# Old score products in rooms of their own, their sums behind the norm, and another order of the first transfers

## The chip, the cores and the metric

The kernel runs on one core of one Trainium2 chip. The metric is the device time of one execution in microseconds (us), as the median of several runs. Engines are named as the profile names them: PE (TensorE's matmuls; PEld its weight loads), DVE (VectorE), ACT (ScalarE), POOL (GpSimd) and SP (the sync engine, which here does nothing but wait and issue transfers).

## What is computed

Input `w` is four batches of 512 tokens with 128 channels. Two residual steps follow each other:

- Step 0: `x = x + attn0(norm(x)) * silu(ffn0(norm(x)))`. `attn0` has 16 heads of 8 channels over the 512 tokens of a batch, with relative positions: the score of query i and key j is `(q_i + u)·k_j + (q_i + v)·r_(shifted)`, where the second product is computed against 1023 sinusoidal positions and shifted row by row. `ffn0` is a gated feed-forward of width 384 with integer weights.
- Step 1: `x = x + attn1(norm(x)) * silu(moe(norm(x)))`. `attn1` takes the four batches as its sequence: for each token place there are 4 x 4 scores per head (so sixteen score blocks, one for each pair of batches n and m), a softmax over them, and a projection. `moe` has 8 experts, of which each token uses two.

## The kernel before, in words

**Main loop.** There are 64 pairs (4 batches x 16 heads), written out as n = 0..63, and each has four query tiles i = 0..3. For each pair the position products ("raw", `raw`, line 1370) are made four pairs ahead (`AHEAD = 4`): PE writes five chunks into PSUM, ACT (line 749) and DVE (line 1008) copy them into one of two rooms `raw_sb`, SP stores them as one "strip" in HBM in two halves (`store_window`, line 427) and loads them back with rows that each begin one place earlier (`load_window`, line 438) into one of three rooms `bd_rooms`; this round trip is the relative shift. Then `scores` (PE, line 1424), `add_scores` with the row maximum (DVE, line 1028), `shift` (POOL, line 581), a transpose (PE, 1434), the exponentials (ACT, 763), the product with the values (PE, 1446) and every second pair a turn back of the outputs (`collect`, PE, line 1490; copied out by DVE's `outputs`, line 1035). A raw chunk can be copied out only when the strip two pairs earlier has left its room (`window_out`).

**What rides in the loop.** The q, k and v of batch b+1 are made during batch b. They are split in three bf16 parts on ACT (lines 683, 685, 690) and DVE (961, 964, 970), stored to HBM by SP (`store_part`, line 390) and loaded for two pairs at a time (`load_qv`, line 401, for the raw products; `load_quk`, lines 414 and 416, for the scores). The room of a part is used again two parts later, so ACT's `part1(5)`, which comes in pair 3, waits until the store of part 3 has landed. The feed-forward, and step 1's projection and experts for the batch before, are also spread over the loop.

**The lead-in.** SP issues everything in a fixed, written order (lines 441 to 461): the position table's first four heads and the parts of batch 0, then strips, the other heads of the position table (`store_rp`, five transfers; `load_rp`), and the loads for later pairs. All of SP's transfers go through one queue. PE runs the raw products of pairs 0 to 3 first; the loop then begins with the raw products of pair 4, which need `load_rp(1)` and `load_qv(2)`.

**The end.** The last four tiles leave POOL room for the first four of nine "old" score products of step 1 (`old_dots`, line 617, its multiply at line 338): block products q of batch n times k of batch m for the three batches whose q and k are ready. DVE sums each over the channels of a head (`old_sums`, line 1147). The nine products use two rooms in turn, so from the third on POOL waits until the sum of the product two before it is done (`dots_sum`). After the loop POOL does `expert_sum(2, 3)` (lines 608 to 611) and products 4 to 8. DVE meanwhile finishes step 0 of the last batch: `over`, `divided`, `gated_out`, `added` (lines 1208, 1213, 1219, 1225) first for the heads 0 to 13, then, after `outputs(31)`, for the last two, then mean and variance (1067, 1074), a semaphore `x2_ready`, ACT's square root (781), the norm's factors (1081, 1082) and the normed tiles (ACT 881, DVE 1246). PE turns them, and computes the router's logits (1644) and q, k, v (1648); DVE then makes the router's choice (from line 1094), the last score blocks (from 1258), the softmax, the values and the results, and SP stores the output.

The written order on SP is the one part of the program that the change touches in the lead-in:

```python
            load_qv(1)
            store_window(0)
            load_quk(0)
            store_rp(1, AHEAD, H)
            store_window(1)
            load_rp(1, AHEAD, 2 * AHEAD)
            load_window(0)
            store_window(2)
            load_qv(2)
            load_window(1)
            store_window(3)
            load_qv(3)
            sp.dma_start(wo1, Wo.rearrange("e h d -> h e d")).then_inc(in_w1, 16)
            load_quk(1)
```

Of the kernel before, what the change touches and what calls it, by code (L numbers as in the profile page):

```python
# [9 lines left out]
AX = mybir.AxisListType  # L10
# [6 lines left out]
NB, L, D = 4, 512, 128  # L17
H, DH = 16, 8
TPB = L // P
# [15 lines left out]
AHEAD = 4  # L35
# [52 lines left out]
def build(nc, w, Wq, Wk, Wv, Wr, u_bias, v_bias, w_gate, w_up, w_down,  # L88
          Wqkv, bqkv, Wproj, bproj, Wr1, Wi, Wo, c_small, c_place, out):
    ctx = ExitStack()  # L90
    with ctx:
# [47 lines left out]
        wo1 = second_v[:, 0:E_CNT * D].rearrange("p (e c) -> p e c", e=E_CNT)  # L139
# [3 lines left out]
        work = sb("work", [P, 7680])  # L143

        def area(at, *shape):
# [11 lines left out]
        bd_rooms = [arena[:, 2 * RAWC:2 * RAWC + TPB * L], arena[:, 2 * RAWC + TPB * L:2 * RAWC + 2 * TPB * L],  # L157
                    turned_w_room]
# [7 lines left out]
        def B(i):  # L166
            return bank[i // 2][:, i % 2, :]

        in_x = [sem(f"in_x{i}") for i in range(2)]
        in_wr, in_place, in_w0, in_wint, in_w1, in_small, in_bias, in_b1 = (  # L170
            sem(n) for n in ("in_wr", "in_place", "in_w0", "in_wint", "in_w1", "in_small", "in_bias", "in_b1"))
        block = ctx.enter_context(nc.Block())

        S = {}
# [132 lines left out]

        l1_st = qkv_st[:, :, :].rearrange("p t c -> p (t c)")
        late_lo = l1_st[:, 1536:1536 + TPB * E_CNT].rearrange("p (t e) -> p t e", t=TPB)
        dot_rooms = [work[:, 4608:4608 + L], l1_st[:, 1024:1024 + L]]  # L310
        OLD = (NB - 1) * (NB - 1)
        IN_HEADS = 4
        FIRST_OLD = TPB * PAIRS - TPB - 2
# [17 lines left out]
        def old_slot(n, i):  # L331

            return TPB * n + i - FIRST_OLD

        def old_product(eng, p):

            n, m = divmod(p, NB - 1)
            return eng.tensor_tensor(dot_rooms[p % 2].rearrange("p (i c) -> p i c", i=TPB), l1[:, n, :, 0:D],
                                     l1[:, m, :, D:2 * D], ALU.mult)

        def value_product(eng, i, n):
# [12 lines left out]
        def _(sp):  # L354
# [15 lines left out]
            def store_rp(k, lo, hi):  # L370

                for s in range(SLOTS):
                    sp.dma_start(rp_parts[s, :, lo:hi].rearrange("d h n -> h d n"),
                                 rp_split[lo * DH:hi * DH, s % SPLITS, :]).then_inc(rp_out[k], 16)

            def load_rp(k, lo, hi):

                sp.wait_ge(rp_out[min(k, 1)], 16 * SLOTS)
                for r in range(SPLITS):
                    rows = slice(r * SPLITS * DH, (r + 1) * SPLITS * DH)  # L380
                    sp.dma_start(rp_st[rows, lo:hi, :].rearrange("a h n -> a (h n)"),
                                 rp_parts[r:r + SPLITS, :, lo:hi].rearrange("s d h n -> (s d) (h n)")).then_inc(ld_rp[k], 16)
# [9 lines left out]
            def load_qv(g):  # L392

                b, h = divmod(GROUP * g, H)
                if h == 0:
                    after_parts(sp, 3 * b)
                if g >= 2:
                    sp.wait_ge(S["raw_done"], CHUNKS * GROUP * (g - 1))
                for r in range(SPLITS):
                    rows = slice(r * SPLITS * DH, (r + 1) * SPLITS * DH)  # L400
                    sp.dma_start(qv_st[rows, g % 2, :, 0:L],  # L401
                                 qv_parts[b, h:h + GROUP].rearrange("h s d n -> (s d) h n")).then_inc(ld_qv[g % 2], 16)

            def load_quk(g):

                b, h = divmod(GROUP * g, H)
                if h == 0:
                    after_parts(sp, 3 * b + 1)
                    after_parts(sp, 3 * b + 2)
                if g >= 2:  # L410
                    sp.wait_ge(S["scored"], TPB * GROUP * (g - 1))
                for r in range(SPLITS):
                    rows = slice(r * SPLITS * DH, (r + 1) * SPLITS * DH)
                    sp.dma_start(qu_st[rows, g % 2],
                                 qu_parts[b, h:h + GROUP].rearrange("h s d n -> (s d) h n")).then_inc(ld_quk[g % 2], 16)
                    sp.dma_start(k_st[rows, g % 2],
                                 k_parts[b, h:h + GROUP, r:r + SPLITS].rearrange("h s d n -> (s d) h n")).then_inc(ld_quk[g % 2], 16)

            def store_window(n):

                for half in range(2):
                    for c in ((0, 1, 2), (3, 4))[half]:
                        after_raw_out(sp, CHUNKS * n + c)
                    if n >= AHEAD and half == 0:
                        sp.wait_ge(window_in[(n - AHEAD) % BD_RING], 16 * ((n - AHEAD) // BD_RING + 1))
                    cols = slice(half * RAWC // 2, (half + 1) * RAWC // 2)
                    sp.dma_start(windows[n % AHEAD, :, cols], raw_sb[:, n % 2, cols]).then_inc(window_out[n % 2][half], 16)
# [18 lines left out]
            store_part(1)  # L446
            store_part(2)
            load_qv(1)
            store_window(0)
            load_quk(0)  # L450
            store_rp(1, AHEAD, H)
            store_window(1)
            load_rp(1, AHEAD, 2 * AHEAD)
            load_window(0)
            store_window(2)
            load_qv(2)
            load_window(1)
            store_window(3)
            load_qv(3)
            sp.dma_start(wo1, Wo.rearrange("e h d -> h e d")).then_inc(in_w1, 16)  # L460
            load_quk(1)
            def store_l1(b):

# [41 lines left out]
        def _(pool):  # L505
# [97 lines left out]
            def expert_sum(b, i):  # L603

                k = TPB * b + i
                tmp = gated[:, :]
                pool.wait_ge(S["gated"], k + 1)
                done(pool.tensor_tensor(tmp[:, 0:2 * D], tmp[:, 0:2 * D], tmp[:, 2 * D:4 * D], ALU.add))
                done(pool.tensor_tensor(tmp[:, 0:D], tmp[:, 0:D], tmp[:, D:2 * D], ALU.add))
                pool.wait_ge(S["moe_own"], k + 1)  # L610
                pool.tensor_tensor(moe[:, k, :], moe[:, k, :], tmp[:, 0:D], ALU.add).then_inc(S["moe_part"], 1)

            def old_dots(p):

                if p == 0:
                    pool.wait_ge(S["l1_in"], 16)
                if p >= 2:
                    pool.wait_ge(S["dots_sum"], p - 1)
                old_product(pool, p).then_inc(S["dots_old"], 1)

            for n in range(PAIRS):
                b, at = l1_step(n)
                for i in range(TPB):
# [22 lines left out]
                    if 0 <= old_slot(n, i) < IN_HEADS:  # L646
                        old_dots(old_slot(n, i))

            expert_sum(NB - 2, TPB - 1)
            for p in range(IN_HEADS, OLD):  # L650
                old_dots(p)

        @block.scalar
        def _(act):
# [157 lines left out]
            def moe_tanh(b):  # L812

                if b < NB - 1:
                    act.wait_ge(S["moe_part"], TPB * b + TPB)
                    src = batch(moe, b)
                else:
                    act.wait_ge(S["late_sum"], TPB)
                    src = B(SUM3).rearrange("p (t c) -> p t c", t=TPB)
                act.activation(th_moe(b), src, ACT.Tanh, scale=0.5).then_inc(S["gth"], 1)  # L820
# [51 lines left out]
            output_out(PAIRS - 1)  # L872

            last = NB - 1
            moe_tanh(last - 1)
            deviations(last)

            for i in range(2):
# [9 lines left out]
            for i in range(TPB):  # L888
                act.wait_ge(S["qkvd"], TPB * last + i + 1)
                act.activation(l1[:, last, i, :], B(QKV3[i])[:, 0:3 * D], ACT.Copy).then_inc(S["qkvb"], 1)  # L890

            def late_experts(i):

# [27 lines left out]
        def _(dve):  # L921
# [212 lines left out]
            def moe_gate(b):  # L1134

                dve.wait_ge(S["gth"], b + 1)
                m = batch(moe, b)
                dve.scalar_tensor_tensor(out=m, in0=th_moe(b), scalar=1.0,
                                         in1=m if b < NB - 1 else B(SUM3).rearrange("p (t c) -> p t c", t=TPB),
                                         op0=ALU.add, op1=ALU.mult)\  # L1140
                    .then_inc(S["moe_gated"], 1)

            def old_sums(p):

                n, m = divmod(p, NB - 1)
                dve.wait_ge(S["dots_old"], p + 1)
                dve.tensor_reduce(sc[:, n, m, :], dot_rooms[p % 2].rearrange("p (a d) -> p a d", d=DH), AX.X, ALU.add)\
                    .then_inc(S["dots_sum"], 1)

            for n in range(PAIRS):  # L1150
# [78 lines left out]
            d = divided(0, early, d)  # L1229
            d = gated_out(0, early, d)  # L1230
            d = added(0, early, d)
            old_sums(IN_HEADS)
            old_sums(IN_HEADS + 1)
            outputs(PAIRS // 2 - 1)
            d = over(early, H)
            d = divided(early, H, d)
# [6 lines left out]
            for i in range(2, TPB):  # L1243
# [1 line left out]
                dve.wait_ge(S["offset"], NB)  # L1245
                dve.tensor_scalar(xn[:, t, :], x[:, t, :], rstd[:, t:t + 1], offset[:, t:t + 1],
                                  ALU.mult, ALU.add).then_inc(S["xn3_v"], 1)
            moe_gate(last - 1)
            for p in range(IN_HEADS + 2, OLD):
                old_sums(p)  # L1250
            ranked = router_max(last)
            router_gate(last, ranked)
# [15 lines left out]
            link(dve.tensor_tensor(top, two[:, :, 0], two[:, :, 1], ALU.max))  # L1268
            dve.tensor_tensor(sc, sc, top.unsqueeze(2).to_broadcast([P, NB, NB, TPB * H]), ALU.subtract).then_inc(S["pmax"], 1)

            dve.wait_ge(S["pexp"], 1)
            link(dve.tensor_tensor(two, sc[:, :, 0:2], sc[:, :, 2:4], ALU.add))
            link(dve.tensor_tensor(total, two[:, :, 0], two[:, :, 1], ALU.add))
# [445 lines left out]
```

## Time and profile before

| what | us |
|---|---|
| median of 3 runs | 620.02 (619.56 to 622.64) |
| the profiled execution's own time | 622.67 |
| its span in the trace | 620.9 |
| PE busy / PEld busy | 495.4 / 316.8 |
| DVE busy / ACT busy / POOL busy | 388.5 / 345.2 / 256.8 |
| bytes moved by DMA | 185.17 MB, mean 298 GB/s |

Busy times are sums over the whole span of 620.9 us. The profiled execution has 1.77 us outside the span (622.67 - 620.9) and is 2.65 us above the median. Times of rows below count from the span's start.

### The profile page before, as it was taken

The page shows a single profiled execution, that of the slowest core. Times are in us where ns is not written, and L with a number is a line of the kernel's source. Part 1 is how long each engine was busy: PE and PEld are TensorE (multiplying, and loading weights), DVE is VectorE, ACT ScalarE, POOL GpSimd, SP SyncE. Part 2 cuts the span into 40 slices and gives each one's busy share as a digit, 9 for nine tenths or more (in the row PEclk, how much of TensorE's full clock was granted, in tenths as well). Part 3 has the DMA queues.
Part 4 walks back from the last instruction along what each step waited for, and adds up shares of the span by engine and source line. Part 5 has one row for each costly group of instructions (what it writes and reads, how often), then busy time and mean ns, then how long its engine had stood idle before and what let it go on. Part 6 is the DMA issues. An engine that isn't in the chain of part 4 may idle for free.

```text
span 620.9 us, 10745 instructions
## 1 busy us (share of the span) xinstructions
PE 495.4 (80%) x3333; PEld 316.8 (51%) x3333; DVE 388.5 (63%) x980; ACT 345.2 (56%) x675; POOL 256.8 (41%) x372
## 2 busy tenths in 40 slices
PE   3452868889868788998888799888897998884975
PEld 1211545566545456655555466554654765442563
DVE  2541655665556575686667655866784567567896
ACT  3531654655655565765666656565776665344520
POOL 2801424434435443434545434355554444485000
PEclk9755787989989889999999899999997999896975
DMA  7689989999998999999999999999999999910002
GB/s 200 182 277 338 294 283 358 325 353 348 351 335 319 325 374 328 369 368 381 351 355 350 352 339 333 347 372 363 356 335 372 347 332 386 393 68 1 1 0 68
DMA packets 87819, 185.17 MB, mean 298 GB/s; under 512 B 8252, under 2 KB 37436, under 8 KB 87420
## 3 DMA queue, kind: packets, MB, share of 16 engines
q1 hardware_dynamic: 86148, 183.01, 84.4%
q10 hardware_dynamic: 1520, 1.22, 0.7%
q8 instruction: 27, 0.44, 0.3%
q0 software_dynamic: 96, 0.26, 0.2%
q14 instruction: 28, 0.23, 0.1%
HBM read 90.09 MB, written 94.37 MB: 297 GB/s over the span
## 4 chain that ended last, share of the span: by engine, by line
PE 40%; DMA 19%; DVE 15%; ACT 8%; issue 7%; SPq 7%; POOL 3%; ACTq 0%; DVEq 0%; POOLq 0%
DMA windows<-work 12%; PE bank L1434 9%; PE bank L1370 7%; PE bank L1446 6%; PE bank L1424 4%; PE bank L1490 4%; PE bank L1516 3%; ACT work L749 3%; DMA qv_st<-qv_parts 2%; DVE work L1028 2%; DVE xn L1128 2%; DMA qv_parts<-qkv_st 2%; PE bank L1402 2%; DVE arena L343 2%; SPq L401 2%
## 5 line engine op out<-in xcount | busy, mean ns | idle before, releaser
L581 POOL TENSOR_SCALAR work<-work,s_max 128x512 f32<-128x512 f32 x256 | 183.7, 718 | 275.3 <-DVE s_max L1028 274.6
L763 ACT ACTIVATE arena<-bank 128x512 f32<-128x512 f32 x256 | 152.3, 607 | 104.4 <-PE bank L1434 103.8
L749 ACT ACTIVATE work<-bank 128x512 f32<-128x512 f32 x192 | 114.5, 598 | 109.8 <-PE bank L1370 69.2
L1028 DVE CUSTOM_DVE_ANT_0 work<-bank,arena 128x512 f32<-128x512 f32 x172 | 117.7, 685 | 77.7 <-PE bank L1424 75.2
L1434 PE MATMUL bank<-small,work 128*128 128x128 f32 x1024 | 160.3, 280 | 2.9 <-POOL work L581 1.6
L1434 PEld LDWEIGHTS bank<-small,work 128*128 128x128 f32 x1024 | 131.1, 145 | 48.2 <-issue 20.8
L1370 PE MATMUL bank<-rp_st,qv_st 72*128 72x128 bf16 (+2 forms) x768 | 122.1, 270 | 38.8 <-DMA qv_st<-qv_parts 16.0
L1008 DVE COPY work<-bank 128x512 f32<-128x512 f32 x128 | 88.2, 689 | 59.6 <-PE bank L1370 58.6
L1370 PEld LDWEIGHTS bank<-rp_st,qv_st 72*128 72x128 bf16 x768 | 63.1, 105 | 106.9 <-issue 53.2
L1424 PE MATMUL bank<-k_st,qu_st 72*128 72x512 bf16 x256 | 100.1, 391 | 1.9 <-DVE s_max L1028 1.9
L1028 DVE CUSTOM_DVE_ANT_0 work<-bank,w_nat 128x512 f32<-128x512 f32 x84 | 57.5, 686 | 36.7 <-PE bank L1424 36.5
L1446 PE MATMUL bank<-arena,v_ext 128*32 128x512 f32 x512 | 74.5, 657 | 0.7 <-ACT arena L763 0.7
L1490 PE MATMUL bank<-small,arena 128*128 128x18 f32 x256 | 33.8, 266 | 13.2 <-DVE wT L964 3.8
L1490 PEld LDWEIGHTS bank<-small,arena 128*128 128x128 f32 x256 | 32.0, 196 | 18.8 <-issue 16.5
L1516 PE MATMUL bank<-wT 128*128 128x512 f32 x64 | 32.8, 612 | 10.5 <-DVE xn L1128 7.9
L1424 PEld LDWEIGHTS bank<-k_st,qu_st 72*128 72x128 bf16 x256 | 25.8, 101 | 12.7 <-DVE s_max L1028 4.1
L1394 PE MATMUL bank<-xn,w_nat 128*128 128x512 f16 x24 | 8.1, 424 | 19.8 <-DVE xnT L988 19.8
L1028 DVE DVE_READ_ACCUMULATOR2_ANT s_max<- 128x1 f32 x256 | 21.2, 83 | 0.0
L1516 PEld LDWEIGHTS bank<-wT 128*128 128x128 f32 x64 | 11.1, 190 | 19.7 <-DVE xn L1128 11.6
L771 ACT ACTIVATE arena<-bank 128x512 f32<-128x512 f32 x32 | 19.1, 598 | 1.6 <-PE bank L1446 1.6
L988 DVE SCALAR_TENSOR_TENSOR xnT<-b_row,bank 128x512 f32<-128x512 f32 x12 | 8.3, 688 | 17.2 <-ACT b_row L735 17.2
L1446 PEld LDWEIGHTS bank<-arena,v_ext 128*32 128x32 f32 x512 | 10.4, 112 | 12.8 <-issue 11.9
(189 smaller groups left out, 476.5 us busy)
## 6 DMA issues: line engine op xcount, KB each, us to landing
windows<-work SPq DMA_DIRECT2D x128, 640.0 KB, 9.5
arena<-windows SPq DMA_DIRECT2D x43, 1024.0 KB, 10.3
w_nat<-windows SPq DMA_DIRECT2D x21, 1024.0 KB, 9.5
qv_st<-qv_parts SPq DMA_DIRECT2D x96, 48.0 KB
qu_st<-qu_parts SPq DMA_DIRECT2D x96, 48.0 KB
k_st<-k_parts SPq DMA_DIRECT2D x96, 48.0 KB
l_rows<-qkv_st SPq DMA_DIRECT2D x3, 768.0 KB, 11.1
work<-l_rows SPq DMA_DIRECT2D x1, 2304.0 KB, 11.5
```

The lines of the kernel that those rows point to most:

```text
L581: pool.tensor_scalar(s_sb[:, U % 4, :], s_sb[:, U % 4, :], -1.0, s_max[:, U % 8:U % 8 + 1], ALU.mult, ALU.add).then_inc(S["shifted"], 1)
L749: act.activation(raw_spot(g), raw_bank(g), ACT.Copy).then_inc(S["raw_act"], 1)
L763: act.activation(probT[:, n % 2, :, i * P:(i + 1) * P], B(2 + U % 2).rearrange("p (c q) -> p c q", c=TPB), ACT.Exp, scale=SCALE).then_inc( ...
L771: act.activation(o_sb[:, n // 2 % 2, :], B(6), ACT.Copy).then_inc(S["o_out"], 1)
L1008: dve.tensor_copy(raw_spot(g), raw_bank(g)).then_inc(S["raw_dve"], 1)
L1028: dve.tensor_tensor_reduce(s_sb[:, U % 4, :], B(U % 2), bd[n % BD_RING][:, i, :], -1.0, BIG, ALU.add, ALU.min, s_max[:, U % 8:U % 8 + 1]). ...
L1370: ins = pe.matmul(raw_bank(g)[:, at:at + width], qv_st[0:ROWS, slot, n % GROUP, q:q + P], rp_st[0:ROWS, h, e:e + width], start=True, stop= ...
L1424: pe.matmul(B(U % 2), qu_st[0:ROWS, slot, n % GROUP, i * P:(i + 1) * P], k_st[0:ROWS, slot, n % GROUP, :], start=True, stop=True).then_inc ...
L1434: ins = pe.transpose(B(2 + U % 2)[:, c * P:(c + 1) * P], s_sb[:, U % 4, c * P:(c + 1) * P], ident)
L1446: ins = pe.matmul(B(6)[c * VS:(c + 1) * VS, :], v_ext[:, b % 2, c, h, :], probT[:, n % 2, c, :], start=(n % 2 == 0), stop=(n % 2 == 1))
L1490: ins = pe.matmul(B(7)[:, i * OW:(i + 1) * OW], o_sb[:, g % 2, i * P:(i + 1) * P], pick, start=True, stop=True)
L1516: pe.matmul(dst, xT1[:, i * P:(i + 1) * P], wc[:, 4 * half * D:4 * (half + 1) * D], start=True, stop=True)\
```

## The change

Five things are done.

- The products 4 to 8 get rooms: 4 and 5 keep the two old ones, 6, 7 and 8 get three rooms in the second strip room (`bd_rooms[1]`), which no strip uses any more by then. POOL waits for a sum only up to product 5.
- POOL does the products 4 to 8 before `expert_sum(2, 3)`, and holds product 7 until `x2_ready` of the last batch.
- DVE no longer sums the products 4 and 5 ahead of `outputs(31)`: all five sums stand behind the last norm's tiles.
- ACT's `moe_tanh(2)` moves from ahead of the last square root to behind the copies of q, k and v, and DVE's `moe_gate(2)` from behind the last norm to behind the subtraction of the softmax's maximum.
- SP's order in the lead-in: the load of `Wo` goes ahead of `store_window(0)`; `store_window(1)` ahead of `store_rp(1)`; `load_rp(1)` behind `load_window(0)` and `store_window(2)`; `load_qv(2)` behind `load_window(1)` and `store_window(3)`.

```diff
-        dot_rooms = [work[:, 4608:4608 + L], l1_st[:, 1024:1024 + L]]
+        late_room = bd_rooms[1]
+        dot_rooms = [work[:, 4608:4608 + L], l1_st[:, 1024:1024 + L], late_room[:, 0:L], late_room[:, L:2 * L],
+                     late_room[:, 2 * L:3 * L]]
...
+        def dot_room(p):
+
+            return dot_rooms[p % 2 if p < IN_HEADS + 2 else p - IN_HEADS]
...
             load_qv(1)
+            sp.dma_start(wo1, Wo.rearrange("e h d -> h e d")).then_inc(in_w1, 16)
             store_window(0)
             load_quk(0)
+            store_window(1)
             store_rp(1, AHEAD, H)
-            store_window(1)
-            load_rp(1, AHEAD, 2 * AHEAD)
             load_window(0)
             store_window(2)
-            load_qv(2)
+            load_rp(1, AHEAD, 2 * AHEAD)
             load_window(1)
             store_window(3)
+            load_qv(2)
             load_qv(3)
-            sp.dma_start(wo1, Wo.rearrange("e h d -> h e d")).then_inc(in_w1, 16)
             load_quk(1)
...
-                if p >= 2:
+                if 2 <= p < IN_HEADS + 2:
                     pool.wait_ge(S["dots_sum"], p - 1)
...
+            for p in range(IN_HEADS, OLD):
+                if p == IN_HEADS + 3:
+                    pool.wait_ge(S["x2_ready"], NB)
+                old_dots(p)
             expert_sum(NB - 2, TPB - 1)
-            for p in range(IN_HEADS, OLD):
-                old_dots(p)
...
             last = NB - 1
-            moe_tanh(last - 1)
             deviations(last)
...
+            moe_tanh(last - 1)
+
             def late_experts(i):
...
             d = added(0, early, d)
-            old_sums(IN_HEADS)
-            old_sums(IN_HEADS + 1)
             outputs(PAIRS // 2 - 1)
...
-            moe_gate(last - 1)
-            for p in range(IN_HEADS + 2, OLD):
+            for p in range(IN_HEADS, OLD):
                 old_sums(p)
             ranked = router_max(last)
             router_gate(last, ranked)
...
             dve.tensor_tensor(sc, sc, top.unsqueeze(2).to_broadcast([P, NB, NB, TPB * H]), ALU.subtract).then_inc(S["pmax"], 1)
 
+            moe_gate(last - 1)
             dve.wait_ge(S["pexp"], 1)
```

## Rows read from the trace of the kernel before

**Rows 1.** Page, part 2: tenths that the DMA engines are busy, by slice.

```profile
DMA  7689989999998999999999999999999999910002
```

**Rows 2.** Page, part 4: shares of the chain that ended last.

```profile
PE 40%; DMA 19%; DVE 15%; ACT 8%; issue 7%; SPq 7%; POOL 3%; ACTq 0%; DVEq 0%; POOLq 0%
```

**Rows 3.** Windows: stretch, length, busy of five engines, PE clock, DMA share, GB/s.

```profile
36.00:43.00 7.00, 3.20 (x14) 0.95 (x14) 4.77 (x27) 1.87 (x4) 0.00 (x0) 0.50 0.65 201
51.00:62.00 11.00, 3.12 (x14) 2.05 (x14) 1.07 (x3) 1.40 (x3) 1.84 (x4) 0.50 1.02 392
```

**Rows 4.** Timeline of SP's issues: start, length, line, transfer, count.

```profile
36.97 4.00 SPq L373 DMA_DIRECT2D rp_parts<-arena  x5
...
47.55 2.08 SPq L401 DMA_DIRECT2D qv_st<-qv_parts  x3
...
68.66 0.47 SPq L438 DMA_DIRECT2D arena<-windows  x1
```

**Rows 5.** Chain of waits in the lead-in: start, length, what.

```profile
41.09 4.47 DMA windows<-work
...
48.44 10.09 DMA qv_st<-qv_parts
```

**Rows 6.** DMA issues: transfer, count, KB each, median us from issue to landing.

```profile
windows<-work SPq DMA_DIRECT2D x128, 640.0 KB, 9.5
...
v_ext<-in_L_ffn_Wo SPq DMA_DIRECT2D x1, 512.0 KB, 12.2
```

**Rows 7.** Timeline of DVE before strip 1's store, and of PE at pairs 0, 3, 4.

```profile
35.71 0.69 DVE L1008 COPY work<-bank 128x512 f32<-128x512 f32 x1 [0.70 <-PE bank L1370]
...
58.88 0.58 PE L1370 MATMUL bank<-rp_st,qv_st 72*128 72x128 bf16 x2 [9.65 <-DMA qv_st<-qv_parts]
...
83.46 0.39 PE L1370 MATMUL bank<-rp_st,qv_st 72*128 72x128 bf16 x2
...
97.91 0.61 PE L1370 MATMUL bank<-rp_st,qv_st 72*128 72x128 bf16 x2
```

**Rows 8.** What pair 3 waits for: ACT's wait, the chain, strip 3's load.

```profile
ACT work L749 <- DMA windows<-work: 4.2, 1, 4.2
...
79.25 11.31 DMA qv_parts<-qkv_st
...
arena<-windows SPq DMA_DIRECT2D x1, 1024.0 KB, 17.1
```

**Rows 9.** Timeline of DVE at the end of the loop.

```profile
558.14 0.63 DVE L1213 TENSOR_TENSOR ffn<-ffn,wT 128x448 f32<-128x448 f32 x1
...
562.20 0.69 DVE L1147 TENSOR_REDUCE qkv_st<-work 128x64 f32<-128x512 f32 x1 [1.58 <-POOL work L338]
...
564.03 0.22 DVE L1035 COPY o_all<-bank 128x72 f32<-128x72 f32 x1
...
564.53 0.23 DVE L1213 TENSOR_TENSOR ffn<-ffn,wT 128x64 f32<-128x64 f32 x1
564.79 1.17 DVE L1219 TENSOR_TENSOR ffn<-ffn,o_all 128x64 f32<-128x64 f32 x1
...
567.16 0.38 DVE L1074 BATCH_NORM_AGGREGATE mean_var<-stats 128x2 f32<-128x6 f32 x4
...
568.17 0.16 DVE L1082 SCALAR_TENSOR_TENSOR offset<-mean_var,rstd 128x4 f32<-128x4 f32 x1
```

**Rows 10.** Timeline of POOL after its last shift.

```profile
558.17 1.17 POOL L608 TENSOR_TENSOR gated<-gated 128x256 f32<-128x256 f32 x1
...
560.90 1.26 POOL L338 TENSOR_TENSOR work<-work 128x512 f32<-128x512 f32 x1
```

**Rows 11.** Timelines behind the loop: PE's last collect, and two of DVE's waits.

```profile
561.39 1.07 PE L1490 MATMUL bank<-small,arena 128*128 128x18 f32 x8 [0.72 <-ACT arena L771]
...
573.22 0.19 DVE L1094 COPY qkv_st<-bank 128x32 f32<-128x32 f32 x1 [0.98 <-PE bank L1644]
...
588.14 0.69 DVE L1272 TENSOR_TENSOR v_ext<-qkv_st 128x512 f32<-128x512 f32 x1 [1.12 <-ACT qkv_st L906]
```

More of the change, by code:

```diff
@@ L333, in old_slot @@
             return TPB * n + i - FIRST_OLD
+        def dot_room(p):
+            return dot_rooms[p % 2 if p < IN_HEADS + 2 else p - IN_HEADS]
         def old_product(eng, p):
             n, m = divmod(p, NB - 1)
-            return eng.tensor_tensor(dot_rooms[p % 2].rearrange("p (i c) -> p i c", i=TPB), l1[:, n, :, 0:D],
+            return eng.tensor_tensor(dot_room(p).rearrange("p (i c) -> p i c", i=TPB), l1[:, n, :, 0:D],
                                      l1[:, m, :, D:2 * D], ALU.mult)
@@ L1146, in old_sums @@
                 dve.wait_ge(S["dots_old"], p + 1)
-                dve.tensor_reduce(sc[:, n, m, :], dot_rooms[p % 2].rearrange("p (a d) -> p a d", d=DH), AX.X, ALU.add)\
+                dve.tensor_reduce(sc[:, n, m, :], dot_room(p).rearrange("p (a d) -> p a d", d=DH), AX.X, ALU.add)\
                     .then_inc(S["dots_sum"], 1)
```

## The prediction, made before the changed kernel was run

> **What bounds the kernel now.** I read the slices of DMA use first, then the chain of waits, then the two places that the change touches, in timelines. In the slices the reader is to see 9 or 8 from the fourth to the thirty-fifth, and nothing behind it: the loop keeps the transfers full, the tail uses none [rows 1]. The chain is 40% PE and 19% DMA [rows 2]: PE's own order sets the pace for stretches, and again and again a landing holds it. So the loop is bounded by both at once, and a gain in the lead-in is kept only if both come out earlier.
>
> Two places are loose. In the lead-in the transfers are at 0.65 of their time and 201 GB/s from 36 to 43 us, against 392 GB/s and no idle share from 51 to 62 [rows 3]. In that hole SP spends 4.00 us on issuing the five stores of the position table (line 373), some 0.8 us each, and strip 1's store comes behind them at 41.09 [rows 4, 5], though DVE had written its last chunk by 36.40 [rows 7]. PE then idles 9.65 us until load_qv(2) has landed, at 48.44 + 10.09 = 58.53, and starts the loop at 58.88 [rows 5, 7]. In the tail DVE waits 1.58 us for POOL's product 4 and stands until 564.03 before `outputs(31)`, though PE's collect had ended at 561.39 + 1.07 = 562.46 [rows 9, 11].
>
> Durations are from one profiled execution (622.67, span 620.9). It is 2.65 over the median 620.02; I work out differences in it and take them from the median.
>
> **The lead-in, step by step.** SP's sequence is the same number of issues, so its own issuing time changes nowhere; only places in the one queue do.
> 1. Wo goes ahead of strip 0's store: 512 KB [rows 6]. It fills the queue where nothing waited, and delays strip 0's landing by 0.52 MB at 392 GB/s = 1.3 us. The rooms of strip 0 are wanted again only when ACT and DVE have done the other batches' statistics, so I cost it nothing; uncovered it would cost these 1.3.
> 2. Strip 1's store goes ahead of the table's stores: at about 37.0 instead of 41.09, so 4.1 us earlier [rows 4, 5]; raw pair 3, which needs its room, no longer waits for that landing. The table's stores are issued beside 1.31 MB of strip that keep the engines full.
> 3. What this returns to the queue is bounded by two readings of the hole: by busy share 7.0 x (1 - 0.65) = 2.5 us, by bytes 7.0 x (1 - 201/392) = 3.4 us [rows 3]. I take 3.0. From below it is 0, if the table's stores are slow by their form and not by the issue; above, Wo at 32 us adds perhaps 0.6, so 4.0.
> 4. load_rp(1) behind strip 0's load and strip 2's store: it waits for the table's stores to land, and now strips are queued meanwhile. Behind SP's wait stand strip 1's load and strip 3's store; they are needed no earlier. Nothing.
> 5. load_qv(2) now stands behind strip 1's load (1024 KB), strip 3's two halves (2 x 640 KB) and Wo (512 KB) [rows 6, 8]: 2816 KB = 2.88 MB, at 392 GB/s 7.4 us. It lands at 58.5 + 7.4 - 3.0 = 62.9, and PE starts at 63.3, **4.4 us later** than now. That is the price, and the question is who pays it.
> 6. Now pair 3. It begins at 83.46 and pair 4 at 97.91, so 14.45 us [rows 7], where the mean pair takes (561.39 - 58.88)/64 = 7.85 [rows 7, 11]. The excess is landings: strip 3's load was issued at 68.66 and lands 17.1 later, at 85.8 [rows 4, 8]; ACT waits 4.2 us for a strip's landing; and the store of part 3 lands only at 79.25 + 11.31 = 90.56 [rows 8], without which `part1(5)` can't be written. All of these sit behind the queue that the lead-in filled. With the queue 3.0 us further they land at 82.8 and 87.6. PE reaches pair 3 at 83.46 + 4.4 = 87.9, finds all of it there, and takes 7.85: pair 4 begins at 95.8 instead of 97.9, **2.1 us earlier**, with the queue 3.0 earlier.
>
> I take 2.5 us of gain for the lead-in, between PE's 2.1 and the queue's 3.0, since both set the loop. Bounds: +7.4 (the whole price, with no hole refilled) and -4.0.
>
> **The tail.** A pattern first: L1219 on 64 columns took 1.17 us, while L1213 of the same shape just before it took 0.23 [rows 9]. POOL's products run through that time, four in a row from 560.90, 1.23 to 1.26 apart [rows 10]. So a DVE step with two operands in SBUF and a POOL step of this kind don't overlap: the second stands for up to the whole length of the first. Without the collision the step is 0.94 us shorter.
>
> The Trainium skill, SBUF — State Buffer, section "Who interferes with whom", has the same as a rule: a DVE instruction with two SBUF inputs and a GpSimd instruction that reads SBUF exclude each other, and whichever starts first keeps the port for its whole length. By that rule line 1082, with its two inputs in SBUF, would be held by product 7, which the change sets free at that very moment, and the tail would give 1.4 us as summed below; without it 2.1. No row of before has these two together.
>
> Steps: POOL is free at 558.2 and now takes products 4, 5, 6 at once, in turn with DVE's three steps over 448 columns (L1213 took 0.63; once released, some 0.5) [rows 9, 10]: 558.14 + 0.63 + 3 x 1.23 + 2 x 0.5 = 563.5. `outputs(31)` needs only the collect, so it runs at 562.5, 1.5 us earlier; its next two-operand step (L1213) waits for product 6, until 563.5. From there to the end of the variances it took 567.54 - 564.53 = 3.01, less the 0.94 of the collision: 2.07 [rows 9]. So `x2_ready` comes at 565.6 instead of 567.54, **2.0 earlier**. Product 7 then starts, 1.26, to 566.9; L1082, ready at 565.6 + (568.17 - 567.54) = 566.2, runs behind it to 567.0 instead of 568.33: the norm's factors come **1.4 earlier**. Bounds: 2.5 if DVE slips in ahead of POOL both times, 0.1 if product 8 too gets ahead of L1082 (another 1.26).
>
> What follows moves along: PE's turn, logits, q, k, v, and then DVE's score blocks, a chain of single steps to the end. The edits costed at nothing:
> - Five sums behind the norm, where `moe_gate` and three stood: two sums of 0.69 more and one 512-column step of 0.69 less, +0.7, inside DVE's 0.98 of idle before the logits [rows 9, 11]. Without that cover they cost 0.7.
> - `moe_gate` in the softmax's wait: DVE waits 1.12 for the exponentials, and a step over 512 columns is 0.69 [rows 11]. Uncovered 0.7.
> - `moe_tanh` and `expert_sum` later: only that `moe_gate` waits for them; ACT writes one 512-column step more between q, k, v and the experts. Uncovered 0.7 each.
>
> **Sum:** -2.5 - 1.4 = -3.9 us; 622.67 becomes 618.8, the median 620.02 becomes **616.1**.
>
> **Rivals.**
> - *The late start is passed on* (slower). The landing of part 3's store hangs on its own issue, which SP reaches only behind strip 5's store, and that comes a fixed time after PE's start. If it then still takes its 11.31 us [rows 8], pair 3 waits as long as now and PE's start is paid in full: +4.4, up to +7.4 with no hole refilled, less 1.4: 623.0 to 627, middle 624. It decides when part 3's store lands later than 90.56. For it: chain stretches that are PE's alone. Against: the 17.1 us of strip 3's load are time in a full queue, and the later PE, the emptier that queue.
> - *Only the tail counts.* The loop gives the lead-in back, because other waits follow in it (DMA 19% of the chain): 620.0 - 1.4 = 618.6. For it: 480 us of loop lie between. Against: a queue that is always full passes on each us that it was ahead.
> - *Only the lead-in counts.* POOL's three products in a row hold DVE as long as its waits did, or L1082 waits twice: 617.5.
> - *More of both.* All of the hole (4.0) and no collision at L1082 (2.1 to 2.5): 613.5.
>
> **Chances.** Forecast 0.50 (its own range 614 to 618.2), passed on 0.12, only the tail 0.16, only the lead-in 0.10, more of both 0.12. A measurement of this kernel can tell about 0.5%, 3.1 us, from no change, so faster means under 616.9. From the forecast 0.33 lies there and 0.17 above; more of both all 0.12; the two halves 0.05 of 0.26; passed on is beyond 623.1 with 0.09. Sum: faster 0.50, same 0.41, slower 0.09. The range 611.8 to 621.0 holds the forecast, both halves, and most of more of both, and leaves out passed on.
>
> **What would show each step.** In the changed trace: strip 1's store issued near 37 and the share from 36 to 43 near 1; PE's first loop matmul near 63; pair 4's first raw matmul near 96 (at 102 the late start is passed on); no ACT wait for a strip in pair 3. In the tail, with times counted from the last shift's end (558.2 now): `outputs(31)` at +4.3 instead of +5.8, L1082 ending at +8.8 instead of +10.1, and longer than 0.16 if product 7 holds it. Wrong would be: load_qv(2) landing well behind 65, a DMA share under 0.9 between 60 and 100 us (the queue run dry), or DVE waiting for the sums at the logits.

## The result and the profile after

The change makes the kernel slower: 624.12 us (median of 20 runs, 617.71 to 629.52) against 619.81 in the same session, a ratio of 1.0069, 95% interval 1.0036 to 1.0102, or some 4.3 us. Single runs of one kernel scatter by about 2% here; ratios leave out the runs that lie far above a kernel's fastest, so they differ a little from a quotient of the medians and flatter a kernel that scatters more. The profiled execution of after took 623.74 (span 621.9), only 1.07 more than that of before, which lay 2.65 above its median. So the traces are compared place by place, and what a place is worth is taken from timed experiments.

Lines of the changed file are 6 to 9 higher: raw 1377, scores 1431, strip store 433, strip load 444, `load_qv` 407, `store_part` 396, the old product 344, their sums 1156, the norm's offset 1091, its tiles 1253.

Page of after, part 2 (DMA in tenths by slice, answers [rows 1]) and part 4 (shares of the chain, [rows 2]):

```profile
DMA  7689699999999999999999999999999899920002
...
PE 44%; DMA 16%; DVE 15%; SPq 9%; ACT 7%; issue 7%; POOL 2%; ACTq 0%; DVEq 0%; POOLq 0%
```

At this grain the hole at 36 us, within the third slice, does not show. What shows is a new one: the fifth slice, 62 to 78 us, falls from 9 to 6. The chain has 4 points more of PE and 2 more of SP's queue, 3 fewer of transfers.

Windows of after, columns as in [rows 3]:

```profile
32.00:36.00 4.00, 3.14 (x15) 1.21 (x15) 2.17 (x7) 1.79 (x3) 0.00 (x0) 0.50 0.77 247
36.00:43.00 7.00, 2.99 (x16) 1.13 (x14) 4.01 (x24) 2.53 (x6) 0.00 (x0) 0.50 0.98 370
43.00:46.00 3.00, 1.54 (x7) 0.37 (x5) 1.33 (x3) 1.13 (x2) 0.00 (x0) 0.50 0.83 270
46.00:51.00 5.00, 0.00 (x0) 0.00 (x0) 0.36 (x3) 0.00 (x0) 1.75 (x4) 0.50 0.98 295
51.00:62.00 11.00, 0.00 (x0) 0.00 (x0) 0.00 (x0) 0.00 (x0) 0.00 (x0) 0.50 1.01 347
68.00:76.00 8.00, 6.77 (x25) 3.88 (x24) 4.91 (x11) 6.27 (x11) 2.23 (x4) 0.62 0.45 165
...
0.00:100.00 100.00, 51.66 (x268) 29.10 (x269) 41.80 (x110) 40.88 (x71) 33.33 (x50) 0.72 0.83 261
```

The same view of before, of stretches that the prediction did not look at closely enough:

```profile
32.00:36.00 4.00, 3.12 (x16) 1.11 (x14) 1.67 (x3) 1.98 (x4) 0.08 (x1) 0.50 0.91 337
...
43.00:46.00 3.00, 0.61 (x3) 0.23 (x3) 0.14 (x1) 0.36 (x1) 0.00 (x0) 0.50 1.00 394
46.00:51.00 5.00, 1.70 (x7) 0.50 (x7) 1.69 (x4) 1.33 (x3) 0.59 (x2) 0.50 0.92 215
...
68.00:76.00 8.00, 6.45 (x44) 5.30 (x45) 5.01 (x12) 5.47 (x12) 2.56 (x3) 0.79 1.07 338
...
0.00:100.00 100.00, 55.43 (x275) 31.08 (x276) 42.50 (x112) 41.32 (x72) 32.81 (x51) 0.73 0.86 271
```

Read the last two columns. From 36 to 43 the change gains what it set out to gain (0.98 against 0.65). From 68 to 76 it loses more: 0.45 against 1.07, that is 8 x 0.55 = 4.4 us of idle time in the mean of the 16 DMA engines. Over the first 100 us it has moved 1.0 MB less (261 against 271 GB/s).

Why the queue runs dry stands in SP's issues (timeline of SP in after: start, length, line, transfer, count; answers [rows 4]):

```profile
37.95 0.82 SPq L433 DMA_DIRECT2D windows<-work  x2
38.82 5.43 SPq L379 DMA_DIRECT2D rp_parts<-arena  x5
...
47.42 2.30 SPq L387 DMA_DIRECT2D rp_st<-rp_parts  x3
...
52.05 3.31 SPq L407 DMA_DIRECT2D qv_st<-qv_parts  x6
...
59.16 0.50 SPq L444 DMA_DIRECT2D w_nat<-windows  x1
69.81 4.16 SPq L433 DMA_DIRECT2D windows<-work  x2
74.02 1.53 SPq L387 DMA_DIRECT2D rp_st<-rp_parts  x3
75.66 0.39 SPq L444 DMA_DIRECT2D arena<-windows  x1
```

Between 59.66 and 69.81 SP issues nothing: it stands at the store of strip 4. That strip is what PE makes in the loop's first pair. Before, it was stored from 64.91 on:

```profile
64.33 0.39 SPq L438 DMA_DIRECT2D w_nat<-windows  x1
64.91 2.01 SPq L427 DMA_DIRECT2D windows<-work  x2
```

Behind the waiting store stand the load of the next heads of the position table and the load of strip 3, now issued at 75.66 instead of 68.66 [rows 4], 7.0 us later.

PE's first raw products of the loop, and of pairs 3 and 4 (timeline of PE in after; answers [rows 7]), and two steps of the chain of waits (answers [rows 5, 8]):

```profile
65.60 0.58 PE L1377 MATMUL bank<-rp_st,qv_st 72*128 72x128 bf16 x2 [20.27 <-DMA qv_st<-qv_parts]
...
88.72 0.39 PE L1377 MATMUL bank<-rp_st,qv_st 72*128 72x128 bf16 x2
...
99.55 0.61 PE L1377 MATMUL bank<-rp_st,qv_st 72*128 72x128 bf16 x2
```

```profile
52.90 12.35 DMA qv_st<-qv_parts
...
84.54 8.03 DMA qv_parts<-qkv_st
```

`load_qv(2)` lands at 65.25, PE starts 6.72 us later than before, reaches pair 3 5.26 later and pair 4 1.64 later. The store of part 3 lands at 92.57; before it was 90.56.

The tail is shorter, but by less than forecast. Timeline of DVE behind the loop (answers [rows 9]), then of POOL (answers [rows 10]); the last shift ends at 560.19:

```profile
564.47 0.23 DVE L1044 COPY o_all<-bank 128x72 f32<-128x72 f32 x1 [0.52 <-PE bank L1497]
...
566.66 0.38 DVE L1083 BATCH_NORM_AGGREGATE mean_var<-stats 128x2 f32<-128x6 f32 x4
...
567.68 0.78 DVE L1091 SCALAR_TENSOR_TENSOR offset<-mean_var,rstd 128x4 f32<-128x4 f32 x1
568.50 1.93 DVE L1253 TENSOR_SCALAR xn<-x,rstd,offset 128x128 f32<-128x128 f32 x2
```

```profile
560.15 1.72 POOL L344 TENSOR_TENSOR work<-work 128x512 f32<-128x512 f32 x1
...
567.18 2.49 POOL L344 TENSOR_TENSOR arena<-work 128x512 f32<-128x512 f32 x2 [2.09 <-DVEq L1248]
```

`outputs(31)` starts at +4.28 and `x2_ready` comes at +6.85 (before +9.34). Then product 7 and product 8 start at that very signal, and both of DVE's next steps lose time to them: line 1091 takes 0.78 instead of 0.16, and the two tiles of line 1253 take 1.93 where before's two took 0.60. From the last shift's end to the program's last instruction (DVE's addition of the result, line 1300) it is 59.01 us, 59.96 before.

### The profile page after: what moved, and what is told of

Read it like the earlier page. It is cut to its first block, busy times and chain, and to the rows that moved or that the text cites. A ratio compares the mean times of both kernels' runs of the same rounds, so it can differ in the third digit from the quotient of the medians.

```text
span 621.9 us, 10745 instructions
## 1 busy us (share of the span) xinstructions
PE 496.7 (80%) x3333; PEld 318.0 (51%) x3333; DVE 390.6 (63%) x980; ACT 345.9 (56%) x675; POOL 258.7 (42%) x372
## 4 chain that ended last, share of the span: by engine, by line
PE 44%; DMA 16%; DVE 15%; SPq 9%; ACT 7%; issue 7%; POOL 2%; ACTq 0%; DVEq 0%; POOLq 0%
PE bank L1441 10%; DMA windows<-work 9%; PE bank L1377 7%; PE bank L1453 7%; PE bank L1431 5%; PE bank L1497 4%; PE bank L1523 3%; SPq L396 3%; DMA qv_st<-qv_parts 3%; DVE work L1037 2%; ACT work L757 2%; DVE xn L1137 2%; PE bank L1409 2%; DVE arena L349 2%; ACT gated L817 1%
## 5 line engine op out<-in xcount | busy, mean ns | idle before, releaser
L1441 PEld LDWEIGHTS bank<-small,work 128*128 128x128 f32 x1024 | 132.5, 146 | 46.7 <-issue 21.2
L1431 PE MATMUL bank<-k_st,qu_st 72*128 72x512 bf16 x256 | 101.4, 396 | 0.9 <-DVE s_max L1037 0.9
L1453 PE MATMUL bank<-arena,v_ext 128*32 128x512 f32 x512 | 75.8, 667 | 0.7 <-ACT arena L771 0.7
```

Of the source, the lines that this page charges most:

```text
L1431: pe.matmul(B(U % 2), qu_st[0:ROWS, slot, n % GROUP, i * P:(i + 1) * P], k_st[0:ROWS, slot, n % GROUP, :], start=True, stop=True).then_inc ...
L1441: ins = pe.transpose(B(2 + U % 2)[:, c * P:(c + 1) * P], s_sb[:, U % 4, c * P:(c + 1) * P], ident)
L1453: ins = pe.matmul(B(6)[c * VS:(c + 1) * VS, :], v_ext[:, b % 2, c, h, :], probT[:, n % 2, c, :], start=(n % 2 == 0), stop=(n % 2 == 1))
```

## The experiments

Two questions were put. In which half is the loss, and by what: by the queue that runs dry ("Q"), or by PE's late start as such ("P")? And what does the tail keep of its gain? Each kernel was timed beside the kernel before; ratios are to that, with the 95% interval.

**The halves.** `tail_only` is the change with SP's order of before; `lead_only` is the change's order on SP with everything else as before.

> The change's tail with the lead-in's order of before. Theory A (the lead-in costs all of the loss, the tail gives the 0.95 us that the changed trace shows between the last shift's end and the end): about 1 us faster than before, PE's loop starts near 59 us, the share of DMA from 68 to 76 us is about 1. Theory B (the tail costs, the lead-in is neutral because the loop gives everything back): slower than before by about 4 us, though its loop ends as that of before.

> The change's order of the first transfers with the tail of before. Theory A: slower than before by about 5 us (the change's 4.3 plus the tail's 0.95 that is missing here), PE's loop starts near 65 us, DMA share under 0.6 from 68 to 76 us. Theory B: the time of before within 1 us.

Measured: `tail_only` 0.9992 (0.9958 to 1.0027), `lead_only` 1.0087 (1.0050 to 1.0124). The loss is all in the lead-in, 5.4 us of it; the tail is 58.98 us long in the first and 59.93 in the second, so its 0.95 us are real, though too small to be told from the times.

**One line back.** `qv2_up` is the change with `load_qv(2)` ahead of strip 1's load and strip 3's store again, and with the rest of the new order:

```diff
             load_rp(1, AHEAD, 2 * AHEAD)
+            load_qv(2)
             load_window(1)
             store_window(3)
-            load_qv(2)
             load_qv(3)
```

> The change with one line moved back: load_qv(2) stands again ahead of load_window(1) and store_window(3). Theory A1 (of the lead-in, the place of load_qv(2) is what costs: PE starts late, strip 4 comes late, the queue runs dry): PE starts by about 59 us, DMA share from 68 to 76 us above 0.9, and the time is 1 to 4 us under before. Theory A2 (the dry queue comes from another part of the order, Wo or the table's stores behind strip 1): PE starts late still or the time stays within 1 us of the changed kernel.

Measured: 0.9990 (0.9956 to 1.0025). The whole loss is gone. Windows of `qv2_up`:

```profile
36.00:43.00 7.00, 3.26 (x14) 1.04 (x14) 4.78 (x27) 1.87 (x4) 0.00 (x0) 0.50 1.03 385
...
68.00:76.00 8.00, 6.28 (x46) 4.90 (x44) 5.73 (x12) 6.86 (x14) 2.45 (x3) 0.89 1.01 314
...
0.00:100.00 100.00, 56.08 (x272) 30.89 (x273) 42.58 (x112) 41.35 (x72) 33.05 (x51) 0.73 0.87 271
```

So the place of this one load carries the loss. But look at the last row too: the hole at 36 is filled, none opens at 68, and still 271 GB/s over the first 100 us are no more than before's 271. Filling that hole was worth nothing by itself.

**PE earlier.** `tail_qv2_early` is `tail_only` with `load_qv(2)` right behind `load_quk(0)`.

> The change's tail and the order of before, but load_qv(2) right behind load_quk(0), ahead of the table's stores. Theory A1: what then holds PE is the table's second load, so PE starts near 51 us, 8 us earlier than before, the strips 4 and 5 are never late, and the time is 2 to 6 us under before. A rival (the loop is held by the queue's total of bytes, not by PE's start): PE starts early but pairs 1 to 3 wait for their strips, and the time is that of tail_only within 1 us.

Measured: PE's first scores at 53.71 (before 59.26), ratio 0.9995 (0.9952 to 1.0037). Five and a half microseconds of earlier start on PE are not seen in the time, as the rival had it. The trace shows where they go. ACT waits 6.64 us for a strip's landing (4.25 before), and the store of part 3, on which pair 3 hangs, lands only 1.1 us earlier than before (chain of waits of `tail_qv2_early`):

```profile
77.26 12.22 DMA qv_parts<-qkv_st
```

That is 89.48 against 90.56, and at pair 4 PE's lead is 1.1 us (first scores 97.20, before 98.31). An early PE gains nothing, though a late one loses.

**Less behind the waiting store.** `lrp2_up` is the change with `load_rp(2)` issued behind `load_quk(1)`, not behind strip 4's store, so that SP has one thing more to issue while it would stand.

> The changed kernel, with the load of the table's last eight heads (load_rp(2), 1152 KB, which waits for nothing that PE makes) moved from behind strip 4's store to behind load_quk(1). PE's start stays late. Theory Q (what counts is time in which the queue is dry, since the loop is held by its total): the DMA share from 68 to 76 us rises from 0.45 to about 0.8, and the time falls by about 3 us under the changed kernel, to 0.2% over before. Theory P (what counts is PE's late start, passed on from step to step): the time stays at that of the changed kernel, 0.7% over before.

Measured: 1.0042 (1.0004 to 1.0079). The share from 68 to 76 rises to 0.87, but the rate only to 194 GB/s, PE starts later still (first scores 68.35), and the first 100 us move no more than in `lead_only` (253 GB/s). It gives back 1.7 of the 4.3 us, with intervals that overlap: it lies between the two theories and is inconclusive.

**The price of queue time.** `extra_bytes` is before with two copies of 1 MB in HBM, put on SP's queue in pairs 30 and 34; nothing waits for them but the end.

> The kernel of before with two copies of the 1 MB input inside HBM, in pairs 30 and 34, that nobody uses. Theory Q: the loop is held by the queue's total, so 2.1 MB at some 350 GB/s cost about 6 us, 1% of the time. Theory P: PE's order holds the loop, the copies fit beside it, and the time is that of before within 1 us.

Measured: 1.0052 (1.0016 to 1.0087), or 3.2 us (1.0 to 5.4), for 2.1 MB, which at the expected 350 GB/s are some 6 us of the queue. Queue time in the middle of the loop is not free; the interval ends just under the full price. It speaks for Q more than for P, without deciding.

**The tail's collision.** `tail_hold` is `tail_only` with product 7 held by DVE's two tiles and not by the variances:

```diff
                 if p == IN_HEADS + 3:
-                    pool.wait_ge(S["x2_ready"], NB)
+                    pool.wait_ge(S["xn3_v"], 2)
```

> The change's tail with the first transfers as before, and POOL's product 7 held until DVE has written its two normed tiles instead of until x2_ready. If POOL's products 7 and 8 are what lengthens lines 1091 and 1253 of the changed kernel (0.78 and 1.93 us), these return to 0.16 and 0.60, and from the last shift's end to the program's last instruction it is 1 us less than in the change's tail, so 2 us less than before; the whole time falls by about 2 us (0.3%) under before. If something else lengthens them, both lines and the distance stay.

Measured: 0.9942 (0.9903 to 0.9981). Timeline of DVE, then of POOL, in `tail_hold`:

```profile
564.32 0.16 DVE L1091 SCALAR_TENSOR_TENSOR offset<-mean_var,rstd 128x4 f32<-128x4 f32 x1
564.52 0.60 DVE L1253 TENSOR_SCALAR xn<-x,rstd,offset 128x128 f32<-128x128 f32 x2
```

```profile
565.21 2.50 POOL L344 TENSOR_TENSOR arena<-work 128x512 f32<-128x512 f32 x2 [3.47 <-DVE xn L1253]
```

Both steps have their lengths of before again, and the tail is 57.47 us, 2.49 shorter than before's. That the two were held by the products is shown by this. The kernel was run again among others:

> tail_hold again, as the kernel beside which the next two are read on the same chip. Expected 0.3 to 0.6% under before, 57.5 us from the last shift's end to the end.

Measured: 0.9942 (0.9897 to 0.9987), tail 57.48. It is faster than both kernels. Its single runs scatter more than before's, and the medians of all of them stand at 0.998 and 0.996 of before's, so the 2.5 us of the tail are the size to trust.

**Single moves of the lead-in.** All three are on `tail_hold`, which is the one to compare with. `sw1_first` moves only strip 1's store ahead of the table's stores:

```diff
+            store_window(1)
             store_rp(1, AHEAD, H)
-            store_window(1)
             load_rp(1, AHEAD, 2 * AHEAD)
```

> As tail_hold, with one more edit: store_window(1) ahead of store_rp(1), and nothing else of the change's order (Wo, load_rp(1) and load_qv(2) where they were before). It fills the hole of 36 to 43 us alone. If the hole was lost time (the prediction's term of 3.0 us), it is 2.5 to 3.4 us faster than tail_hold, and the bytes moved by 100 us are 1 MB more than in before. If what is filled there is given back in the next 20 us (the rival), bytes by 100 us and time are those of tail_hold within 1 us.

Measured: 1.0041 (1.0006 to 1.0076), a loss of 1% beside `tail_hold`, which neither expectation had. Window of `sw1_first`:

```profile
46.00:51.00 5.00, 0.44 (x2) 0.00 (x0) 1.00 (x3) 0.55 (x1) 1.75 (x4) 0.50 0.37 93
```

The hole moved: SP reaches `load_rp(1)` and waits until 48.15 for the table's stores to land, with nothing queued behind them. PE starts 3.4 us late, and the store of part 3 lands at 94.38, 3.8 later than before (chain of waits of `sw1_first`):

```profile
81.53 12.85 DMA qv_parts<-qkv_st
```

The change's other move, of `load_rp(1)`, keeps this stretch at 0.98.

`qv2_late` moves only `load_qv(2)` behind strip 1's load and strip 3's store:

> tail_hold with one line moved: load_qv(2) behind load_window(1) and store_window(3), all else in the order of before. Theory A1 (this place alone costs what the change costs): PE starts near 65 us, the DMA share from 68 to 76 us falls under 0.7, and it is about 5 us (0.8%) slower than tail_hold. The rival (the late place only hurts together with Wo and the strip ahead of the table's stores): PE starts near 65 us, but the queue still holds Wo and the loads behind it, the share stays over 0.9 and the time is that of tail_hold within 1.5 us.

Measured: 0.9972 (0.9931 to 1.0012), the share from 68 to 76 at 0.73. Some 2 us slower than `tail_hold`, milder than the 5 that A1 expected, and the intervals overlap. So the late place may cost its full price only together with the change's other moves.

`pe_late` leaves every transfer where before has it, and lets PE alone wait, in front of the loop, until `load_qv(3)` has landed too:

```diff
+            pe.wait_ge(ld_qv[1], 16 * SPLITS * 2)
```

> tail_hold with one wait more on PE: the loop begins only when load_qv(3) has landed, which comes two transfers behind load_qv(2). The order of the queue is that of before. PE so starts at some 65 us, as late as in the change, while the queue still has Wo, load_quk(1) and load_window(2) to do. Theory P (PE's late start is what costs, passed on): about 5 us (0.8%) slower than tail_hold. Theory Q (the dry queue is what costs): the share from 68 to 76 us stays over 0.9 and the time is that of tail_hold within 1.5 us.

Measured: 1.0053 (1.0016 to 1.0089), 1.1% over `tail_hold`. PE's first scores come at 66.39. Window of `pe_late`:

```profile
68.00:76.00 8.00, 6.06 (x25) 3.10 (x23) 4.54 (x11) 5.97 (x11) 2.63 (x4) 0.71 0.66 227
```

A late PE is enough for the loss, with no transfer moved. But the queue ran dry here as well, which I had not expected: strip 4 comes late and SP stands at its store. So P and Q are not parted by it.

**The lead-ins side by side.** "Lead-in" is the ratio's distance from 1 in us (x 620), less what the profile shows the tail to have changed (for `qv2_up`, profiled with PE at a granted clock of 0.59 in the tail's first 10 us where after had 0.77, by that of after). Scores: PE's first of the loop, and its first of pair 5. GB/s: mean over the first 100 us, from the windows view.

| kernel | scores | scores of pair 5 | share 68–76 | GB/s to 100 | lead-in, us |
|---|---|---|---|---|---|
| before | 59.26 | 105.80 | 1.07 | 271 | 0 |
| `tail_qv2_early` | 53.71 | 104.14 | 1.10 | 275 | +0.7 |
| `tail_hold`, both | 58.93, 59.90 | 104.75, 103.96 | 1.07 | 275 | -1.1 |
| `tail_only` | 60.53 | 104.75 | 1.05 | 272 | +0.5 |
| `qv2_up` | 61.7 | 106.38 | 1.01 | 271 | +0.3 |
| `sw1_first` | 62.67 | 110.09 | 1.02 | 255 | +5.0 |
| `qv2_late` | 64.86 | 107.63 | 0.73 | 265 | +0.8 |
| after | 65.97 | 107.58 | 0.45 | 261 | +5.2 |
| `pe_late` | 66.39 | 109.37 | 0.66 | 259 | +5.8 |
| `lead_only` | 67.49 | 110.36 | 0.41 | 254 | +5.4 |
| `lrp2_up` | 68.35 | 107.61 | 0.87 | 253 | +3.6 |

Each lead-in figure is uncertain by some 2 us. The bytes moved by 100 us put the kernels in order: at 265 GB/s and above none loses more than 0.8, at 261 and below all lose 3.6 to 5.8. The line between them is thin. Kernels with before's order in the lead-in lie between 271 and 276 themselves (276 is `extra_bytes`), and by the medians of all runs those above the line lose up to 2.4 (`qv2_late`), those below it 3.9 to 5.9. PE's start does less well: `sw1_first` starts 3.4 late and loses as much as `after`. But PE's own time a few pairs on does as well as the bytes: with before's order pair 5 begins between 103.96 and 105.80, and in every kernel that loses 3.6 or more at 107.58 or later, as in `qv2_late`. At the 347 GB/s of a full stretch, 10 to 18 GB/s over 100 us are 2.9 to 5.2 us of transfers, close to the losses. This is an agreement of one profile with the times, not a proof that the bytes are the cause; over the first 300 us, before and after have moved the same (322 GB/s each).

## Why the prediction was wrong, step by step

**Step 2, partly right.** Strip 1's store is issued at 37.95, 3.1 us earlier and not 4.1: `load_quk(0)`, which stands before it, was issued up to 37.85, where before it ended at 36.92.

**Step 3 failed in size: 3.0 us of refill were 0.9.** I took one stretch and assumed that the rest of the queue keeps its rate. The neighbours gave most of it back. By bytes from 36 to 62: 7 x 370 + 3 x 270 + 5 x 295 + 11 x 347 = 8.69 MB against 7 x 201 + 3 x 394 + 5 x 215 + 11 x 392 = 7.98, so 0.72 MB more; from 32 to 36 it is 4 x (337 - 247) = 0.36 MB less. What is left is 0.36 MB, at 392 GB/s 0.9 us, and even that is within the scatter of kernels with before's order (244 to 253 GB/s over the first 62 us). At `load_qv(2)` none of it is seen: in `qv2_up`, where this load has its old place behind the other moves, it lands at 51.92 + 8.88 = 60.80, 2.3 us later than before, where Wo's 1.3 and a refill of 3.0 would have had it 1.7 earlier. Two rows show where it went: the table's stores took 5.43 us to issue where they had taken 4.00, and the loads that follow wait for their landing until 47.42. The bound from below in that step, "0, if the table's stores are slow by their form", was nearer than the value taken. Putting work into a hole helps only if what stands behind the hole can move up.

**Step 4, borne out.** The move of `load_rp(1)` was not run alone, but `qv2_up` has it and loses nothing; `sw1_first` shows what the move of strip 1's store does without it.

**Step 5, right in its sum.** 58.5 + 7.4 - 0.9 = 65.0, and the load landed at 65.25; of the 2.35 us by which the landing was missed, 2.1 are step 3's. The parts fit less well: from `qv2_up` (60.80) to after (65.25), strip 1's load and strip 3's store cost 4.5 us, not the 6.0 that their 2304 KB give at 392 GB/s. As kernels with before's order start PE anywhere from 58.43 to 60.53 (first scores of `extra_bytes` and `tail_only`), an agreement to 0.25 us is partly luck.

**Step 6 failed, and it decided the sign.** I wrote that all that pair 3 waits for sits behind a queue that the lead-in filled, so that a later PE would find it there. The queue is not independent of PE. SP issues in a written order, and the first thing that it meets after the lead-in's loads is the store of strip 4, which PE's first loop pair makes. A PE that is 6.7 us late makes SP stand, and strip 3's load and part 3's store with it, 7.0 and 5.3 us late. Of the step's details, ACT's wait for a strip did shrink, from 4.2 us [rows 8] to 1.1, and pair 3 did absorb some: it took 10.83 and not 14.45. The list of waits of after from 60 to 100 us (total, times, longest):

```profile
ACT work L757 <- DMA windows<-work: 1.1, 1, 1.1
...
ACT qkv_st L693 <- DMA qv_parts<-qkv_st: 0.8, 1, 0.8
```

But part 3 landed at 92.57, not at 87.6, and pair 4 began at 99.55, not at 95.8: 1.6 us late where 2.1 us early were forecast. PE also worked at a lower granted clock from 68 to 76, 0.62 of full speed against 0.79 (means over its two levels, 1.2 and 2.4 GHz); it had idled 20.27 us just before its start, 9.65 before. A DMA share under 0.9 between 60 and 100 us was named as what would be wrong; it was 0.45.

**The rival.** "The late start is passed on", with a chance of 0.12, is the one that came about: it was to decide when part 3's store lands later than 90.56, and its time was 624. Its landing took 8.03 and not the 11.31 that it was given, and pair 4 began at 99.55, not near the 102 that it had as its sign, so its time was met partly by luck. (By its own terms its upper end is 626.0, not 627.) I set against it that "the later PE, the emptier that queue", and did not ask who fills the queue then.

**The tail, half right.** `outputs(31)` at +4.28 (forecast +4.3). `x2_ready` came 2.49 earlier, not 2.0: product 6 no longer met DVE's steps over the last two heads. The offset was held by product 7 as forecast and ended at +8.27 (+8.8), 1.86 earlier than before; the forecast's own times give 568.33 - 567.0 = 1.3, where it wrote 1.4. What failed is that I went from there to the end with "what follows moves along": the next step, the two tiles on DVE, was held by the products for 1.33 us more. ACT's tiles, which PE's turn had waited for last before, were overtaken by DVE's, and 0.95 us were left of 1.4. The sums behind the norm, `moe_gate` in the softmax's wait and the later `moe_tanh` cost nothing: in `tail_hold` the variances come just as early, at +6.85, and all 2.49 us of that are there at the end.

The Trainium skill, SBUF — State Buffer, section "Who interferes with whom", counts copies, casts and tensor_scalar in DVE's 2-port modes, beside the instructions with two SBUF inputs, as those that contend with GpSimd, and has whoever is second stand for the whole of the first. The trace agrees for line 1253, a tensor_scalar: 1.93 us beside a product, 0.60 without; that it ran in such a mode no run shows. I had applied the rule to line 1091 and not to the line behind it.

**What stays open.** Shown is that the late place of `load_qv(2)` carries the loss in this order (`qv2_up`) and that a late PE alone is enough for one as large (`pe_late`). Whether it is paid through the bytes that were not moved or through PE's own time was not settled; every kernel that starts PE later than 64 us also has a lower DMA share from 68 to 76 (0.41 to 0.87, where the others have 1.01 or more). Nor do the traces show where all of it is paid: by pair 4 after is 1.6 us behind before, of the 5.2 that the times give, and single executions of one kernel differ by more than the rest.

## What to carry to other kernels

A queue that looks full is only as full as its issuer: before a load that starts the compute loop is moved back, find the first issue in the written order that waits for that loop, and count everything behind it as late. Judge a refilled hole by the bytes moved up to a point well behind it, not by the busy share within it. Where one engine's signal releases another, release it behind the last step that the two would collide in, not at the moment the data are ready: that one line was worth 1.5 us here.

## What the runs showed of the hardware

- A DVE tensor_scalar on 128x128 tiles with scalars from SBUF is held by a POOL product: two of them took 1.93 us beside one and 0.60 alone. A four-column step took 0.78 for 0.16.
- In turn with DVE's steps over 448 columns, POOL's product took 1.64 to 1.72 instead of 1.26 to 1.28, and DVE's last two such steps 1.57 each, where before's had taken 1.03 and 0.77 beside `expert_sum`.
- The five stores of the position table took 5.43 us to issue with a strip queued right ahead of them (5.40 in `qv2_up`, 5.38 in `sw1_first`), and 4.00 without.
- 2.1 MB more on a queue that the slices show as full cost 3.2 us (1.0 to 5.4), where at 350 GB/s they are some 6 us.
